# Graph attention with layer norm: the projection by seven half-size products between V's tiles

### What does this kernel compute?

```python
def _L0_gnn_ref(feature, graph, weight, wq, wk):
    output = jnp.einsum('bni,io->bno', feature, weight)
    q = jnp.einsum('bni,io->bno', feature, wq)
    k = jnp.einsum('bni,io->bno', feature, wk)
    alpha = jnp.einsum('bno,bmo->bnm', q, k)
    alpha = jnp.maximum(alpha, 0.0) * (graph != 0).astype(alpha.dtype)
    alpha = jax.nn.softmax(alpha, axis=1)
    return jnp.einsum('bnm,bmo->bno', alpha, output)
x = _layernorm(x + _L0_gnn_ref(x, adj, L0_gnn_weight, L0_gnn_wq, L0_gnn_wk), axis=-1)
```

### What does the change do?

The projection is cut into 2 x 2 blocks, as the scores were: three blocks of A and four sums of them (T1 to T4) are multiplied with three blocks of x^T and the four sums of x^T that the scores use as well. Each of the seven products has two column tiles, two inner tiles and three passes. Sums of products are made partly by going on in the same PSUM bank, partly by a copy on ScalarE (P1, P6) or an addition on VectorE (P5). Three tiles of V go ahead of the projection, interleaved by inner tile, and two behind it; three instead of four stay behind the scores. The loads of w and x^T alternate, and the splits and sums on ScalarE and VectorE have a new order. Two splits of x^T's right half go to GpSimd, and GpSimd's additions of P1 and P5 in the scores go away: there, P1 is copied into the third bank by ScalarE and the next product is accumulated onto it, so VectorE also adds P1 no more, and the lower left quarter is masked straight from PSUM. The core of the diff:

```diff
-    EARLY = 4
+
+    FRONT = 3
+    EARLY = 5
...
-            for h in range(NH):
-                for k in range(KT):
-                    sp.dma_start(xt_raw[:, k, half(h)], x_t[tile(k), half(h)]).then_inc(xt_loaded[h * KT + k], DMA)
-                if h == 0:
-                    sp.dma_start(w_raw, w.rearrange("(k p) e -> p k e", p=P)).then_inc(w_loaded, DMA)
-
-
-            sp.wait_ge(xt_split, KT * NH)
+            for k in range(KT):
+                sp.dma_start(xt_raw[:, k, half(0)], x_t[tile(k), half(0)]).then_inc(xt_loaded[k], DMA)
+                sp.dma_start(w_raw[:, k, :], w[tile(k), :]).then_inc(w_loaded[k], DMA)
+            for k in (0, 2, 1, 3):
+                sp.dma_start(xt_raw[:, k, half(1)], x_t[tile(k), half(1)]).then_inc(xt_loaded[KT + k], DMA)
...
-            for t in range(KT):
-                pe.wait_ge(a_split, t + 1)
-                pe.wait_ge(xt_split, t + 1)
-                for e in range(KT):
-                    mm = passes(q_ps[0][e], (a_hi[:, t, tile(e)], a_lo[:, t, tile(e)]),
-                                (xt_hi[:, t, half(0)], xt_lo[:, t, half(0)]), t == 0, t == KT - 1)
-                    if t == KT - 1:
-                        mm.then_inc(q_done, 1)
...
-            for m in range(EARLY - 1):
-                make_v(m)
...
+            for k in range(KT):
+                pe.wait_ge(xt_split, k + 1)
+                pe.wait_ge(w_split, k + 1)
+                for m in range(FRONT):
+                    mm = v_tile(m, k)
+                    if k == KT - 1:
+                        mm.then_inc(v_done, 1)
+
+
+            def q_product(dst, r, c, onto, done):
+                if c == 0:
+                    pe.wait_ge(a_split, a_split_count(r))
+                hi, lo = a_operand(r)
+                for k in range(KH):
+                    if c == 0 and r in (T1, T2, T3, R22):
+                        pe.wait_ge(s_split, {T1: 0, T2: 1, T3: 2, R22: 3}[r] * KH + k + 1)
+                    mm = passes(dst[c], (hi[:, k, tile(c)], lo[:, k, tile(c)]), x_block(r, k),
+                                k == 0 and not onto, k == KH - 1, onto)
+                mm.then_inc(done, 1)
+
+            q_product(q11_ps, R11, 0, False, q_p1_done)
+
+            pe.wait_ge(v_stored, 1)
+            q_product(q11_ps, R11, 1, False, q_p1_done)
+            for c in range(KH):
+                pe.wait_ge(q_p1_stored, c + 1)
+                q_product(q11_ps, R21, c, True, q11_done)
+            for c in range(KH):
+
+                pe.wait_ge(v_stored, c + 2)
+                q_product(q_t3_ps, T1, c, False, q_p5_done)
+            for c in range(KH):
+                pe.wait_ge(q_p5_added, c + 1)
+                q_product(q22_ps, T2, c, True, q_p6_done)
+            pe.wait_ge(xt_split, KT + KH)
+            for c in range(KH):
+                q_product(q_t3_ps, T4, c, True, q_t3_done)
+            for c in range(KH):
+                pe.wait_ge(q_p6_copied, c + 1)
+                q_product(q22_ps, T3, c, True, q22_done)
+            for c in range(KH):
+                q_product(q12_ps, R22, c, True, q12_done)
+
+
+            pe.wait_ge(b_split, b_lo_count(R11, 0))
+            pe.wait_ge(t_summed, t_count(T2, 0))
+            make_v(FRONT)
+            pe.wait_ge(b_split, b_lo_count(R11, 1))
+            pe.wait_ge(t_summed, t_count(T2, 1))
+            pe.wait_ge(late_xt_split, KH)
+            make_v(FRONT + 1)
...
-                pe.wait_ge(p1_stored, i + 1)
+
+                pe.wait_ge(p1_copied, i + 1)
+                block_product(sum3, T2, True, p6_done)
...
+                dve.wait_ge(a_hi_done, 3)
+                if r == T1:
+                    dve.wait_ge(a12_stored, 1)
+                    nc.vector.tensor_tensor(a_sum(T1), a_block(0, 0), a_sum(T4),
+                                            ALU.subtract).then_inc(a_summed, 1)
+                elif r == T3:
+                    dve.wait_ge(a12_stored, 1)
+                    nc.vector.tensor_tensor(a_sum(T3), a_sum(T4), a_block(1, 1),
+                                            ALU.subtract).then_inc(a_summed, 1)
+                elif r == T2:
+                    dve.wait_ge(a_summed, a_sum_order.index(T1) + 1)
+                    nc.vector.scalar_tensor_tensor(out=a_sum(T2), in0=a_block(1, 1), scalar=-1.0, in1=a_sum(T1),
+                                                   op0=ALU.mult, op1=ALU.subtract).then_inc(a_summed, 1)
+                else:
+                    dve.wait_ge(a_summed, a_sum_order.index(T2) + 1)
+                    nc.vector.tensor_tensor(a_sum(T4), a_block(1, 0), a_sum(T2), ALU.add).then_inc(a_summed, 1)
+
+            def split_a_sum(r):
+
+                dve.wait_ge(at_hi_done, (T1, T2, T4, T3).index(r) + 1)
+                hi, lo = a_operand(r)
+                nc.vector.tensor_tensor(lo, a_sum(r), hi.bitcast(F32), ALU.subtract).then_inc(a_split, 1)
+
+            def add_q_p5(c):
+
+                dve.wait_ge(a_summed, len(a_sum_order))
+                dve.wait_ge(a_split, a_split_count(R22))
+                dve.wait_ge(q_p1_stored, c + 1)
+                dve.wait_ge(q_p5_done, c + 1)
+                nc.vector.tensor_tensor(q22_ps[c], q_t3_ps[c], q11_raw(c), ALU.add).then_inc(q_p5_added, 1)
 
             def sum_x(n):
 
...
+            split_w(3)
+            sum_x(1)
+            sum_a(T1)
+            sum_a(T3)
+            sum_a(T2)
+            sum_a(T4)
+            split_a_sum(T1)
+            split_s(1, 0)
+            split_s(1, 1)
+            sum_x(2)
+            split_a_sum(T2)
+            split_s(2, 0)
+            add_q_p5(0)
+            split_s(2, 1)
+            add_q_p5(1)
+            split_a_sum(T4)
+            split_xt(2, 1)
+            split_xt(3, 1)
+            sum_x(3)
+            split_a_sum(T3)
+            split_s(3, 0)
+            split_s(3, 1)
+            sum_x(4)
+            split_s(4, 0)
+            split_s(4, 1)
             split_b(R11, 0)
+            form_t(T2, 0)
             split_b(R11, 1)
+            form_t(T2, 1)
...
+                dve.wait_ge(p674_done, i + 1)
+                dve.wait_ge(graph_loaded[1], DMA * (i + 1))
+                mask(lower, half(0), group_ps[i][2], c21_masked)
                 clip(2 * i, upper_masked)
                 if i > 0:
                     invert(2 * i - 1)
 
-                dve.wait_ge(c21_done, i + 1)
-                dve.wait_ge(graph_loaded[1], DMA * (i + 1))
-                mask(lower, slice(0, N), probs[:, lower, :], lower_masked)
+                dve.wait_ge(c22_done, i + 1)
+                mask(lower, half(1), probs[:, lower, half(1)], lower_masked)
...
-            for i in range(PAIRS):
-
-                pool.wait_ge(p1_stored, i + 1)
-                pool.wait_ge(p5_stored, i + 1)
-                place = c_place(i, 1, 1)
-                nc.gpsimd.tensor_tensor(place, p1[i], place, ALU.add).then_inc(p1_p5_done, 1)
+
+            pool.wait_ge(s_split, 4 * KH)
+            for k in range(KH):
+
+                pool.wait_ge(xt_hi_done, xt_order.index((k, 1)) + 1)
+                nc.gpsimd.tensor_tensor(xt_lo[:, k, half(1)], xt_raw[:, k, half(1)], xt_hi[:, k, half(1)].bitcast(F32),
+                                        ALU.subtract).then_inc(late_xt_split, 1)
```

More of the change, by code:

```diff
@@ L87, in graph_attention_layernorm @@
         v_raw = sb("v_raw", [P, EARLY, D], F32)
-        p1 = [rows[:, i % 2, :] for i in range(PAIRS)]
         least = sb("least", [P, MT], F32)
@@ L104, in graph_attention_layernorm @@
         a_ps = [ps[:, t, :] for t in range(KT)]
[L105 to L108, removed]
+        q11_ps = [ps[:, bank, :] for bank in (7, 4)]
+        q_t3_ps = [ps[:, bank, :] for bank in (5, 6)]
+        q22_ps = [ps[:, bank, :] for bank in (0, 1)]
+        q12_ps = [ps[:, bank, :] for bank in (2, 3)]
+        v_ps = [ps[:, bank, :] for bank in (4, 5, 6, 7, 4, 7, 4, 5)]
+        group_ps = [[ps[:, bank, :] for bank in ((5, 6, 0), (1, 2, 3))[g % 2]] for g in range(PAIRS)]
+        mix_ps = [ps[:, (6, 0, 1, 2)[n % MIX], :] for n in range(MT)]
         warm_ready = sem("warm_ready")
@@ L114, in graph_attention_layernorm @@
         wk_loaded = [sem(f"wk_loaded{k}") for k in range(KT)]
-        w_loaded = sem("w_loaded")
+        w_loaded = [sem(f"w_loaded{k}") for k in range(KT)]
         xt_loaded = [sem(f"xt_loaded{i}") for i in range(KT * NH)]
@@ L129, in graph_attention_layernorm @@
         a_hi_done = sem("a_hi_done")
+        a12_stored = sem("a12_stored")
+        a_summed = sem("a_summed")
+        at_hi_done = sem("at_hi_done")
         a_split = sem("a_split")
-        q_done = sem("q_done")
-        q_stored = sem("q_stored")
+        late_xt_split = sem("late_xt_split")
+        q_p1_done = sem("q_p1_done")
+        q_p1_stored = sem("q_p1_stored")
+        q11_stored = sem("q11_stored")
+        q11_done = sem("q11_done")
+        q_p5_done = sem("q_p5_done")
+        q_p5_added = sem("q_p5_added")
+        q_p6_done = sem("q_p6_done")
+        q_p6_copied = sem("q_p6_copied")
```

(235 more changed lines are left out.)

116 lines of the change are left out of this document (47 added, 69 removed).

### What did one profiled run look like?

How to read it: one execution, slowest core, us unless ns; L and a number is a source line. 1 busy time by engine, 2 the same in 40 slices (tenths; PEclk the granted TensorE clock), 3 DMA queues, 4 the chain that set the end, 5 groups by cost and what they waited for, 6 DMA issues and landing times.

```text
span 153.1 us, 2169 instructions; the slowest of 8 cores (150.1 to 153.1 us)
## 1 busy us (share of the span) xinstructions
PE 146.4 (96%) x652; PEld 121.3 (79%) x652; DVE 98.2 (64%) x160; ACT 60.5 (40%) x100; POOL 19.1 (12%) x42
## 2 busy tenths in 40 slices
PE   6999999999999999999999999999999999999960
PEld 6988888888888887888888888888888888888840
DVE  0475779999156996967779779864246347428432
ACT  3155765896235371251632536931302210212001
POOL 2000000000000003030300300000031431440721
PEclk9998888999999999999999999888899999999999
DMA  4899980052000000440624408300002232321021
GB/s 130 171 282 273 280 238 2 2 178 96 4 0 0 0 0 0 135 146 0 173 101 133 141 4 215 59 0 2 0 0 74 101 105 75 131 71 68 36 101 68
DMA packets 6587, 13.77 MB, mean 90 GB/s; under 512 B 688, under 2 KB 1200, under 8 KB 6576
## 3 DMA queue, kind: packets, MB, share of 16 engines
q1 hardware_dynamic: 6432, 13.50, 29.6%
q10 hardware_dynamic: 144, 0.13, 0.3%
HBM read 11.53 MB, written 2.10 MB: 89 GB/s over the span
## 4 chain that ended last, share of the span: by engine, by line
PE 96%; DVE 1%; issue 0%; ACT 0%; POOL 0%; DVEq 0%; ACTq 0%; POOLq 0%
PE ps L283 28%; PE ps L284 28%; PE ps L285 28%; PE ps L300 3%; PE ps L334 2%; PE ps L310 2%; PE ps L307 2%; PE ps L348 1%; PE ps L353 1%; PE ps L341 1%; DVE stats L803 0%; DVE xt_raw L929 0%; ACT xt_raw L651 0%; POOL filler_bits L943 0%; PE ps L463 0%
## 5 line engine op out<-in xcount | busy, mean ns | idle before, releaser
L284 PE MATMUL ps<-b_lo,b_hi 128*128 128x512 f32 x64 | 25.5, 398 | 0.0
L283 PE MATMUL ps<-b_hi 128*128 128x512 f32 x64 | 25.5, 398 | 0.0
L285 PE MATMUL ps<-b_hi,b_lo 128*128 128x512 f32 x64 | 25.5, 398 | 0.0
L769 DVE TENSOR_TENSOR b_lo<-probs,b_hi 128x1024 fp32r<-128x1024 f32 x8 | 9.8, 1225 | 16.1 <-ACT b_hi L557 16.1
L557 ACT CAST b_hi<-probs 128x1024 fp32r<-128x1024 f32 x8 | 8.4, 1051 | 22.6 <-PE ps L285 22.6
L958 POOL TENSOR_TENSOR probs<-xt_raw,probs 128x512 f32<-128x512 f32 x4 | 5.2, 1302 | 78.9 <-ACT probs L530 78.9
L283 PEld LDWEIGHTS ps<-b_hi 128*128 128x128 f32 x64 | 12.4, 194 | 2.6
L285 PEld LDWEIGHTS ps<-b_hi,b_lo 128*128 128x128 f32 x64 | 12.4, 194 | 2.6
L284 PEld LDWEIGHTS ps<-b_lo,b_hi 128*128 128x128 f32 x64 | 12.4, 194 | 2.6
L284 PE MATMUL ps<-xt_lo,a_hi 128*128 128x512 f32 x32 | 13.0, 407 | 0.0
L285 PE MATMUL ps<-xt_hi,a_lo 128*128 128x512 f32 x32 | 13.0, 407 | 0.0
(11 more groups left out here) (97 smaller groups left out, 259.9 us busy)
## 6 DMA issues: line engine op xcount, KB each, us to landing
xt_raw<-adj_t SPq DMA_DIRECT2D x8, 512.0 KB, 3.4
xt_raw<-x_t SPq DMA_DIRECT2D x8, 256.0 KB, 10.6
xt_raw<-x SPq DMA_DIRECT2D x8, 256.0 KB, 2.8
out<-xt_raw SPq DMA_DIRECT2D x8, 256.0 KB, 2.1
probs<-wk_t SPq DMA_DIRECT2D x4, 256.0 KB, 5.9
probs<-w SPq DMA_DIRECT2D x1, 1024.0 KB, 12.6
probs<-wq_t SPq DMA_DIRECT2D x2, 256.0 KB, 7.2
probs<-wq_t SPq DMA_DIRECT2D x3, 128.0 KB, 5.9
```

Of the source, the lines that this page charges most:

```text
L283: pe.matmul(dst, left[0], right[0], start=first, stop=False, skip_group_check=onto)
L284: pe.matmul(dst, left[0], right[1], start=False, stop=False, skip_group_check=onto)
L285: return pe.matmul(dst, left[1], right[0], start=False, stop=last, skip_group_check=onto)
L769: nc.vector.tensor_tensor(p_lo[:, n % 2, :, :], probs[:, :, tile(n)], p_hi[:, n % 2, :, :].bitcast(F32), ALU.subtract).then_inc(p_split, 1)
```

### How fast was the old version?

| what | value |
|---|---|
| time, median of 3 runs (range) | 152.96 us (152.93 to 153.16) |
| the profiled execution: its own time / span of the slowest core | 154.44 us / 153.1 us |
| TensorE (PE) busy | 146.4 us, 96% of the span, 652 matmuls |
| VectorE (DVE) / ScalarE (ACT) / GpSimd (POOL) busy | 98.2 / 60.5 / 19.1 us |
| share of TensorE in the chain of waits that ended last | 96% |
| mean granted TensorE clock, 15 to 25 us and 100 to 110 us / 30 to 95 us | 0.81 / 1.00 |

### What was predicted before the run?

The prediction took TensorE to be the bound: 152.96 us less 2.8 us of matmuls plus 0.6 us of waits gives 150.8 us. It stated 150.7 us, range 149.8 to 152.3, with 0.84 for faster.

### Faster or slower?

Run time went down by 1.2%.

| | before | after |
|---|---|---|
| time, median of 5 runs (range) | 152.96 us (152.88 to 153.16) | 151.24 us (150.93 to 151.55) |
| ratio after / before, 95% interval | | 0.9883 (0.9866 to 0.9901) |
| profiled execution: own time / span of the slowest core | 154.44 / 153.1 us | 151.16 / 149.6 us |

The change is 1.72 us faster.

The account below looks back on a forecast made before the run.

Parts of the forecast that it names:

- 2.8 us of matmuls saved: Projection: 84 matmuls instead of 96, so 12 fall away at 0.23 us each, a gain of 2.8 us.
- 0.6 us of new waits: Projection: three TensorE waits of about 0.2 us for sums and splits of A that VectorE now makes.
- thought to be moved only: V tiles: five instead of four ahead of the scores, which begin after the same 144 matmuls; saving shows behind them.
- to begin near 99.1 us: Mix: begins some 3.1 us earlier, near 99.1 us; first probabilities finish splitting at 99.17, so it fits barely.
- Order and handovers, not capacity: VectorE, 17 to 49 us: some 39 operations take 24 of 32 us, so order and handovers decide.
- The strongest way to lose: Projection: each of seven products waits about one 0.6 us operation, 4.2 us in all, giving 154.4 us.
- the two stretches of lower clock: TensorE's granted clock: both lower stretches should stay about as long, so the 12 matmuls count 0.23 us each.

### Why was the prediction right, and where its sum was off?

The forecast was 150.7 us (149.8 to 152.3), from 2.8 us of matmuls saved less 0.6 us of new waits, which adds up to 150.8; 151.24 us was measured, 1.72 us faster than 152.96.

**The main cause is the count of matmuls, as foreseen.** The projection issues 84 instead of 96 matmuls of 128x512 and TensorE starts one every 0.227 us. With 12 matmuls put back (a V tile computed twice) the mean span of the cores was 0.73 us longer than that of the kernel before on the same chip, where the change itself is 2.02 us shorter: 2.75 us, close to 12 x 0.227 = 2.72. The tiles of V (= x W) were thought to be moved only, and they were: behind the scores the three V tiles that were left took 8.25 us instead of 10.88 for four on core 1 of both traces (100.25 - 92.00 and 101.34 - 90.46, starts of their first matmul and of the mix).

**The step that was mis-sized is the waits.** They were put at three of 0.2 us inside the projection. The projection cost half of that from its order, 0.28 us at one product (starts 0.44 and 0.30 us apart instead of 0.23). The largest wait was in a stage that the sum had left out, the first group of the scores: 0.53 us, because ScalarE rounded the T4 tiles of the projection behind a store that waits for TensorE, and VectorE idled 1.72 us and then came late with the addition that T4's bank needs. With those two roundings moved ahead of the store the late start vanished on all eight cores and the scores were 0.5 us shorter; the mean span gained 2.36 instead of 2.02 us, though the times lie within each other's intervals. The third place is the mix of softmax and V, which was to begin near 99.1 us just as its first probabilities end their split; it missed that by 0.17 us: they ended at 100.00 us and it began at 100.25. At all three places TensorE started 0.25 us after the end of the VectorE operation, and the forecast left nothing for that. (It had also let the mix come 3.1 us earlier with 0.26 us a matmul; at the full-clock spacing it is 2.7.) All waits together, measured with the number of matmuls as before, are 0.73 us of the mean span: less than the three places add up to (0.98 us), as the kernel before was not without loss either, with 38.4 us for its scores against 38.7 after the change and 38.2 with the two roundings moved. That 0.73 comes out near the 0.6 allowed is luck, since less than half of it lies where the 0.6 was put.

**Two terms were not in the sum.** V's first three tiles now stand ahead of the projection and want W at 17 to 25 us; before, W was wanted at 30.5 us, and it had landed by 20.8. TensorE therefore waits on most cores for a tile of W or x^T, and since the slowest core sets the time, the worst one counts: 1.00 us between two starts on the slowest core of one run (0.6 us idle behind the split of W), 1.6 us idle in another. With only a quarter of W loaded the starts 0.31 to 0.48 us apart at 20 to 25 us went away and the kernel took 148.88 us instead of 149.41, though 0.24 us of that lies outside the span. The Trainium skill, "DMA: Bandwidth & Descriptors", section "Rules for kernel authors", advises to issue a load early and to wait for it late; these traces agree, as the change waits for W some 13 us sooner than the kernel before and had the waits just named. Not every late load is W's: in the first profile after the change the slowest core lost 0.83 us at 9 to 10 us to a weight of A, whose load the change didn't touch. And the time that lies outside the span of the slowest core rose from 1.28 to 1.54 us (1.34 to 1.56 in the two profiled executions first shown), about a sixth of the gain in time.

**The sum, where the change was run again beside the kernel before:** the change shortened the mean span by 2.02 us; the slowest core's distance took 0.09 and the time outside the span 0.26 of it back, which leaves 1.67 us, as measured (1.69 by the ratio, 151.04 x 0.0112).

**What was said of VectorE held only in part.** "Order and handovers, not capacity" is right from 40 us on: the two splits that the change gave to GpSimd cost nothing when put back on VectorE (1.99 us shorter in the mean span than the kernel before, where the change has 2.02; ratios 0.9878 and 0.9888). It is not right between 24 and 35 us: with two splits of x^T moved into what looked like idle time, six of eight cores got a new wait, up to 1.10 us from start to start, at another product. They are the six on which VectorE had first idled for a late tile of x^T, and then it had no time to spare.

**The strongest way to lose did not come.** A wait of 0.6 us at each of the seven products was feared; one product of the projection in seven waited, for 0.28 us, and that for a split of x^T. By the program's order a product's other column tile, six matmuls or 1.4 us, stands between a bank's last matmul and the next that needs its copy or sum; no run took this away.

**The clock.** The gain was priced at the full clock, on the ground that the two stretches of lower clock would stay about as long. This held for the first: on the slowest core the granted clock was 0.81 from about 13 to 28 us before and from about 18 to 33 us after. The Trainium skill, "TensorE: Matmul & The Clock Gate", section "Seeing it yourself", describes a peak-current limiter that takes a die to 13/16 = 0.81 of its full clock, which agrees with the level; that it holds while the load lasts isn't what these traces show, since the clock is back at 1.00 by 35 us with TensorE busy throughout. The second stretch, at 97 to 112 us, stood on two of the eight cores in the trace before and on none after, so this part of the step can't be judged. With hardly any lower clock (mean 0.993 to 0.996) the change gives the same ratio, 0.9888 for 0.9883, so the level of the clock doesn't decide the gain.

Left open: why the time outside the span grew. It went back (1.54 to 1.30 us) when three of the four loads of W were taken away, and one load of all of W had 1.28; whether their number, their semaphores or the instructions that issue them do it wasn't separated.

### What carries over to other kernels?

Where TensorE is never idle, matmuls taken off it come back at their start-to-start time, here 0.227 us each; the price is paid in waits, so follow each new handover to the end of the stage that uses its result, not only to the end of the stage that is changed. In an engine's program, an operation whose input is ready must not stand behind one that waits for TensorE. An operand pulled forward in TensorE's order is wanted earlier from DMA too, and with eight cores the latest load of the slowest core sets the price.

### What did the hardware show that was not expected?

- A late matmul costs more than its wait: after the late starts at the full clock the next start came 0.30 to 0.32 us later instead of 0.23, some 0.08 us more each time.
- At each of the three late starts that come from VectorE (projection, scores, mix), in the first profile after the change, TensorE began 0.25 us after the VectorE operation had ended.
- The time outside the span of the slowest core moved by 0.24 to 0.26 us with one load of W turned into four and back (1.28, 1.54, 1.30 us, means of 11, 6 and 5 runs; single runs 1.23 to 1.33, 1.50 to 1.59, 1.27 to 1.36).
- At a granted clock of 0.81 matmuls start every 0.262 to 0.263 us, 16% later than 0.227, not the 23% that the ratio of the clocks would give.
